# The low part of the probabilities of the second cross attention, split over VectorE and GpSimd

### What is the reference?

```python
def _L1_xattn_ref(query, key, value, mask, Wq, bq, Wk, bk, Wv, bv, Wo, bo):
    ...
    q = proj(query, Wq, bq)
    k = proj(key, Wk, bk)
    v = proj(value, Wv, bv)
    score = jnp.einsum('bhqd,bhkd->bhqk', q, k) * scale
    score = jnp.where(m == 0, jnp.asarray(-1000000000.0, score.dtype), score)
    p = jax.nn.softmax(score, axis=-1)
    x = jnp.einsum('bhqk,bhkd->bhqd', p, v)
```

### Which lines change?

Of the 128x512 subtraction that makes `p_lo` in each step, VectorE takes columns 0 to 255 (two heads) and GpSimd columns 256 to 511 (two heads). VectorE's half stands at the end of its pass n. The semaphore `plo_done` becomes two, `plo_a` and `plo_b`, and ScalarE and TensorE wait for both.

```diff
@@ -1795,7 +1795,8 @@
     ones_ready, stack_ones, row_zero = sem("a1_onesr"), sem("a1_stackones"), sem("a1_rowz")
     max_mm, max_done, d_ready = sem("a1_maxmm"), sem("a1_maxd"), sem("a1_dr")
     row_mm, row_done = sem("a1_rowmm"), sem("a1_rowd")
-    s_mm, exp_done, phi_done, plo_done, pv_mm = sem("a1_s"), sem("a1_exp"), sem("a1_phid"), sem("a1_plod"), sem("a1_pv")
+    s_mm, exp_done, phi_done, pv_mm = sem("a1_s"), sem("a1_exp"), sem("a1_phid"), sem("a1_pv")
+    plo_a, plo_b = sem("a1_ploa"), sem("a1_plob")
     o_evac, ao_ready = sem("a1_o"), sem("a1_aor")
     ao_out = [sem("a1_ao_out0"), sem("a1_ao_out1")]
     kd_out = [sem("a1_kd_out0"), sem("a1_kd_out1")]
@@ -1924,8 +1925,8 @@
                     pool.wait_ge(phi_done, m + 1)
                     if m >= 3:
                         pool.wait_ge(pv_mm, m - 2)
-                    pool.tensor_tensor(p_lo[:, m % 3, :], p32[:, m % 2, :], p_hi[:, m % 3, :], ALU.subtract)\
-                        .then_inc(plo_done, 1)
+                    pool.tensor_tensor(p_lo[:, m % 3, 256:512], p32[:, m % 2, 256:512], p_hi[:, m % 3, 256:512],
+                                       ALU.subtract).then_inc(plo_b, 1)
                 if n % 4 == 2 and n // 16 + 4 < 4 * B:
                     low(n // 16 + 4, n // 4 % 4)
 
@@ -1955,7 +1956,8 @@
                 u, s = divmod(m, NT)
                 act.wait_ge(s_mm, m + 1)
                 if m >= 2:
-                    act.wait_ge(plo_done, m - 1)
+                    act.wait_ge(plo_a, m - 1)
+                    act.wait_ge(plo_b, m - 1)
                 act.activation(p32[:, m % 2, :], ps[:, m % 2, :], ACT.Exp, bias=mcol[:, u // 4, s:s + 1])\
                    .then_inc(exp_done, 1)
                 act.wait_ge(exp_done, m + 1)
@@ -2060,6 +2062,13 @@
                 step(dve.tensor_tensor(heads(ao[:, u % 2, :], DH1), o32[:], per_head(rs[:], 4, DH1), ALU.mult))
                 dve.tensor_tensor(ao[:, u % 2, :], ao[:, u % 2, :], bv[:, g * P:(g + 1) * P], ALU.add)\
                    .then_inc(ao_ready, 1)
+
+            def weights_low(m):
+                dve.wait_ge(phi_done, m + 1)
+                if m >= 3:
+                    dve.wait_ge(pv_mm, m - 2)
+                dve.tensor_tensor(p_lo[:, m % 3, 0:256], p32[:, m % 2, 0:256], p_hi[:, m % 3, 0:256], ALU.subtract)\
+                   .then_inc(plo_a, 1)
 
             def zero_row(u):
                 dve.wait_ge(s_mm, NT * (u - 2))
@@ -2092,6 +2101,8 @@
                     high(n // 16 + 4, n // 4 % 4)
                 if n % NT == 11 and 3 <= n // NT + 1 < 4 * B:
                     zero_row(n // NT + 1)
+                if 0 <= n - C1LAG < N:
+                    weights_low(n - C1LAG)
                 b, s = divmod(n, 4 * NT)
                 if b + 1 < B and s in (28, 32, 36, 40):
                     read_mask(4 * (b + 1) + (s - 28) // 4)
@@ -2170,7 +2181,8 @@
                         pe.wait_ge(o_evac, u)
                 if s % 4 == 0:
                     pe.wait_ge(vlo_done, m // 4 + 1)
-                pe.wait_ge(plo_done, m + 1)
+                pe.wait_ge(plo_a, m + 1)
+                pe.wait_ge(plo_b, m + 1)
                 for h in range(4):
                     vh = v[:, m % VR, h]
                     o = ps[:, PV, h * VW:(h + 1) * VW]
```

### Where does the old version spend its time?

How to read it: one execution, slowest core, us unless ns; L and a number is a source line. 1 busy time by engine, 2 the same in 40 slices (tenths; PEclk the granted TensorE clock), 3 DMA queues, 4 the chain that set the end, 5 groups by cost and what they waited for, 6 DMA issues and landing times. The chain is left out here.

```text
span 2883.5 us, 56810 instructions
## 1 busy us (share of the span) xinstructions
PE 2461.0 (85%) x21666; PEld 1580.6 (55%) x21666; DVE 1896.8 (66%) x4120; ACT 1599.7 (55%) x2934; POOL 950.5 (33%) x727
## 2 busy tenths in 40 slices
PE   4489999999999999998687779987389999997786
PEld 2235555555555656665335467764266767675342
DVE  4578777777777776665144289996477777763226
ACT  3336666666666665555223278865347777777113
POOL 2312333333433342223100023333446766656000
PEclk9699999999999999999888789998699999997787
DMA  3311121112111110000251179984543434221301
GB/s 119 99 32 41 34 77 46 34 38 78 52 34 38 47 52 5 5 3 5 84 216 63 40 280 349 336 300 143 169 146 111 130 110 131 81 85 42 118 1 75
DMA packets 201502, 277.29 MB, mean 96 GB/s; under 512 B 49408, under 2 KB 128128, under 8 KB 200336
## 3 DMA queue, kind: packets, MB, share of 16 engines
q1 hardware_dynamic: 197280, 265.54, 27.8%
q10 hardware_dynamic: 3312, 6.03, 0.5%
q0 software_dynamic: 640, 2.10, 0.3%
HBM read 225.51 MB, written 48.10 MB: 95 GB/s over the span
## 5 line engine op out<-in xcount | busy, mean ns | idle before, releaser
L544 POOL TENSOR_TENSOR a_plo<-a_p,a_phi 128x512 bf16<-128x512 f32 x272 | 315.9, 1161 | 817.5 <-ACT a_phi L600 816.8
L734 PE MATMUL ps<-w_hi,a_xhi 128*128 128x512 bf16 x1088 | 416.0, 382 | 0.4 <-DVE a_v L623 0.4
L735 PE MATMUL ps<-w_lo,a_xhi 128*128 128x512 bf16 x1088 | 416.0, 382 | 0.0
L736 PE MATMUL ps<-w_hi,a_xlo 128*128 128x512 bf16 x1088 | 415.1, 382 | 0.0
L1927 POOL TENSOR_TENSOR a_plo<-a_p,a_phi 128x512 bf16<-128x512 f32 x256 | 303.4, 1185 | 191.8 <-ACT a_phi L1964 184.5
L566 ACT ACTIVATE a_kraw<-ps 128x256 f32<-128x256 f32 x272 | 104.5, 384 | 412.2 <-PE ps L736 410.4
L623 DVE TENSOR_TENSOR a_v<-ps,a_v 128x256 bf16<-128x256 f32 x272 | 114.9, 422 | 261.5 <-ACT a_v L568 260.0
L2039 DVE CUSTOM_DVE_ANT_0 a_junk<-ps,a_biasrow 128x512 bf16<-128x512 f32 x256 | 176.2, 688 | 115.8 <-PE ps L2144 114.7
L1959 ACT ACTIVATE a_p<-ps,a_mcol 128x512 f32<-128x512 f32 x256 | 175.2, 684 | 101.0 <-PE ps L2162 94.8
L596 ACT ACTIVATE a_p<-ps,a_mcol 128x512 f32<-128x512 f32 x256 | 175.5, 686 | 57.2 <-PE ps L787 57.1
L668 DVE CUSTOM_DVE_ANT_0 a_junk<-ps,a_mrow 128x512 bf16<-128x512 f32 x256 | 174.7, 682 | 13.3 <-PE ps L765 12.9
(11 more groups left out here) (437 smaller groups left out, 7204.3 us busy)
## 6 DMA issues: line engine op xcount, KB each, us to landing
e_wst<-in_L_ffn_W SPq DMA_DIRECT2D x46, 2048.0 KB, 9.8
a_xn<-in_ctx SPq DMA_DIRECT2D x16, 1024.0 KB, 5.5
a_ct<-in_ctxT SPq DMA_DIRECT2D x16, 1024.0 KB, 5.4
a_ks<-k1h_d SPq DMA_DIRECT2D x128, 128.0 KB, 2.5
k1h_d<-a_khi SPq DMA_DIRECT2D x64, 128.0 KB, 2.3
k1l_d<-a_klo SPq DMA_DIRECT2D x64, 128.0 KB, 1.7
a_ks<-k1l_d SPq DMA_DIRECT2D x64, 128.0 KB, 2.7
xh_d<-a_xshi SPq DMA_DIRECT2D x48, 128.0 KB, 1.8
```

Of the source, the lines that this page charges most:

```text
L544: pool.tensor_tensor(p_lo[:, m % 3, :], p32[:, m % 2, :], p_hi[:, m % 3, :], ALU.subtract)\
L734: pe.matmul(out, x_hi[:, c, tile], w_hi[:, c, g, :], start=(c == 0), stop=False)
L735: pe.matmul(out, x_hi[:, c, tile], w_lo[:, c, g, :], start=False, stop=False)
L736: last = pe.matmul(out, x_lo[:, c, tile], w_hi[:, c, g, :], start=False, stop=(c == C - 1))
```

### How long did it take before?

| What | Value |
|---|---|
| Time, median of 3 runs | 2880.97 us (2880.17 to 2882.69) |
| Profiled execution: its own time | 2885.5 us |
| Profiled execution: span | 2883.5 us |
| PE busy | 2461.0 us (85%) |
| DVE busy | 1896.8 us (66%) |
| ACT busy | 1599.7 us (55%) |
| POOL busy | 950.5 us (33%) |

### What happened to the run time?

New time over old: 1.0085, so slower.

The changed kernel takes 2907.35 us (median of 4 runs, 2905.67 to 2907.52) against 2881.83 us for the kernel before, timed beside it. The ratio is 1.0085, with a 95% interval of 1.0068 to 1.0103: slower by 25 us. The profiled executions differ by 22.1 us (spans 2905.6 and 2883.5 us); in them the stage, from its first exponent to its last, takes 563.0 us against 535.8, so it alone is 27.2 us longer, and the rest of these two executions differs by 5 us the other way.

The account below looks back on a forecast made before the run. The prediction took TensorE to set the pace, with VectorE almost full after the change. From 2881 us it added 16 us for late halves and subtracted 7 us at the stage's end: 2890 us, range 2869 to 2914 us.

Parts of the forecast that it names:

- TensorE sets the pace, so freeing GpSimd buys nothing: In the stage's main stretches: TensorE is busy 93 to 95%, GpSimd only 67 to 70%, so relieving GpSimd gains nothing.
- The half takes VectorE 0.35 to 0.5 us: VectorE in each step: the added half takes 0.35 to 0.5 us, filling 1.97 to 2.12 us of a 2.09 us step.
- In one pass of four, that with the low part of the keys, the half ends 0.2 us after TensorE wants it: VectorE's list: half 0.2 us late in about 58 passes, 12 us, plus 4 us at 15 unit changes; 16 us added.
- At the end of the stage the shorter subtraction saves 7 us: End of stage, no projection hiding the subtraction: halving 1161 ns saves near 0.55 us in each of 13 turns, 7 us.
- The way to the other side: Main stretch: VectorE's SBUF work speeds up, it keeps up, only 7 us gain stays, 2874 us; faster by over 0.2%: 0.22.

### Why was the prediction right in its direction and short in its size?

The prediction was 2890 us, in a range of 2869 to 2914 us, slower. The measured time is 2907.35 us against 2881.83 us: it lies in the range, but the loss of 25 us is nearly three times the 9 us forecast.

**The main cause.** TensorE waits at the values product for VectorE's half of the low part, which comes late because of its place in VectorE's ordered list: from 2160 to 2600 us its weight loads waited 41.9 us in 62 waits for that half, where they had waited 5.6 us in 3 for the whole low part before. With the same work on VectorE but nobody reading the half, the kernel took 2880.41 us, 0.9987 of before; 224 steps of the stage took 477.1 us before, 505.6 us with the change, and 479.0 us with the work but without the wait. With the half moved ahead in the list, behind the maximum and in one pass of four ahead of the low part of the values, the same operations took 484.5 us there, and the kernel 2888.22 us, 1.0006 of before. VectorE was busy 400 of 440 us in the run with no reader, and the 224 steps were only 1.9 us longer than before: a nearly full engine was not the main trouble, the order of its work was.

**TensorE sets the pace, so freeing GpSimd buys nothing.** Right. GpSimd's busy share fell from 67 to 70% to about 43%, and no time came of it in the main stretch.

**The half takes VectorE 0.35 to 0.5 us, and its work is then 1.97 to 2.12 us of a step of 2.09.** The half took 0.42 us in 204 of its 256 executions and 1.17 us on the mean in the other 52, each of them beside a GpSimd operation; the mean of all is 0.57 us, above the estimate. VectorE's other work got shorter for it, since GpSimd reads SBUF for a shorter time: the low part of the keys fell from 1018 to 734 ns, the cast of the context from 763 to 585, and such a cast took 0.42 us with GpSimd idle and 0.77 us beside it. VectorE's busy time was 2.0 us a step, as forecast. But the 2.09 us of a step were a mean with the faster end of the stage in it (1.89 us a step); the 224 steps before it took 2.13 us each.

**In one pass of four, that with the low part of the keys, the half ends 0.2 us after TensorE wants it, 12 us in all, and 4 us come at the changes of unit.** This is the term that was mis-sized: together it was 28.5 us and not 16. The mechanism, a half that ends late because it stands late in VectorE's list, was right, and for the pass with the low part of the keys the size was too: from 2160 to 2600 us TensorE's weight loads waited 13.5 us in 21 waits there.

The prediction did not look at the other passes. In the pass with the low part of the values 36 waits add 18.6 us: VectorE stands there waiting for ScalarE's high part of the values, with the half, whose input is ready, behind it, and the half ends 2.61 us after the high part of the probabilities. And three times, where VectorE prepares the mask of the next batch, a reduction of 2.28 us and what follows it hold the half up, and TensorE waits 3.06 us in one piece, 9.2 us together. Behind two of the three the granted clock fell to 0.50 for some 3 us, an estimated 3 us more. In the pass in which VectorE adds the bias to the keys the half meets GpSimd's 1.16 us subtraction for the context, takes up to 1.38 us and ends 2.05 us after the high part; but with the other passes mended and this one left so, the eleven units of 16 steps away from the masks took 370.4 us against 370.8 with no wait for the half, so no loss is seen from it.

What failed is the step of walking only the one pass with the longest operation instead of all four and the rare work on the masks, and of taking an in-order wait ahead of the half as free.

**At the end of the stage the shorter subtraction saves 7 us.** It saved 1.3 us there by the trace, and with the split in the last 26 steps alone the kernel was 0.9992 of before (0.9982 to 1.0003). The prediction took the two halves as side by side. They start 0.04 us apart, and GpSimd's then takes 0.91 us in place of 0.67: the low part is ready 0.99 us after the high one, against 1.23 us for the whole at the end of the stage before. Over 13 turns these 0.24 us make an estimated 3 us, not 7.

**The way to the other side, GpSimd's shorter operation speeds up VectorE's own work, VectorE keeps up, and the time is 2874 us.** Its first half came true in part: VectorE's busy time rose from 1.6 to 2.0 us a step, so an estimated 0.2 of the added 0.57 us came back. Its second didn't, as keeping up on the mean is not the same as handing over in time.

**Open.** With the values product one pass later the split still cost 11.8 us in the 224 steps (487.8 against 476.0 us), nearly all at the start of the stage and at changes of batch, though TensorE no longer waited for the half. There the load on VectorE counts, and part of it is a lower granted clock (0.95 against 1.00 in the first unit of the second batch); which of VectorE's operations does it was not isolated. With the half moved ahead, 5.5 us remain over the kernel with no wait, all in the three units with work on the masks; that the order of that work causes them is read from the trace and was not tried.

### What carries over to other kernels?

Before work is moved to an engine with room, walk that engine's list pass by pass, the rare passes too, and note, for the place of the new operation, when its input is ready, which waits stand ahead of it, and when its reader wants it: here two moves in the list gave back 21 of 28 us with no change in the work. A half given to VectorE and a half to GpSimd, released by one semaphore, do not take half the time: here the whole was ready after 1.23 us and the two halves after 0.99 us, since GpSimd's half took 0.91 us beside VectorE's and 0.67 alone. And a variant that adds slack needs its control: one more pass of lag was worth 10 us to the kernel before by itself, more than the 7 us hoped for from the split.

### What did the runs show of the hardware that was not expected?

- VectorE's 128x256 subtraction of float32 and bf16 in SBUF took 0.42 us alone and 1.33 us when begun 0.11 us into a GpSimd subtraction of 1.16 us. The other way round, GpSimd's took 0.91 us in place of 0.67 when VectorE's had begun 0.04 us earlier.
- VectorE's cast of 128x512 from float32 to bf16 in SBUF took 0.42 us with GpSimd idle and 0.77 us beside it; the maximum, which has PSUM as an input, took 0.69 us in both cases.
- Half the columns cost GpSimd 58% of the time (672 against 1161 ns), not 50%.
- After TensorE had been busy only 0.06 of 2 us, its granted clock was 0.50 for some 3 us; the same idle time spread over 8 us, with TensorE busy at least 1.17 of each 2 us, left it at 1.00.
